# Expert tail of a graph-transformer layer: transposes two tiles ahead in other PSUM banks, row loads six ahead

### What does this kernel compute?

```python
xn = _layernorm(x, axis=-1)
# 53,125 weighted edges, 3,125 nodes, 256 features
msgs = edge_weight[:, None] * xn[src]
agg = segment_sum(msgs, dst, num_segments=3125)
gnn = relu(((1 + eps) * xn + agg) @ w1 + b1) @ w2 + b2
x = x + gnn + linear_attention(xn)          # 8 heads
# mixture of 8 experts, the best 2 per node
u = layernorm(x) * gamma + beta
top_vals, top_idx = top_k(u @ Wr + br, 2)
for e in range(8):
    y_e = gelu(u @ W1[e] + b1[e]) @ W2[e] + b2[e]      # 256 -> 512 -> 256
    y = y + y_e * w_full[..., e, None]
return x + y
```

### What was edited?

The constant `GA`, by how many tiles the row loads run ahead, goes from 4 to 6 in all chunks. `DEEP_FROM` is the second tile of the tail, 48. From it on, the transposes of tile k + 2 follow the first layer of tile k, in banks 6 and 7 by turns, and from tile 50 on the second-layer sums alternate between banks 0 and 3. `xfTe` still has two buffers. The head of the last chunk transposes two tiles, and TensorE waits at tile 48 for the last edge sum.

```diff
-        GA, WA = 4, 3
+        GA, WA = 6, 3
...
+        TAIL_TILES = [item[1] for item in TAIL if item[0] == "tile"]
+        DEEP_FROM = TAIL_TILES[1]
+        def turn_bank(k):
+            return bank[6 + k % 2] if k > DEEP_FROM else bank[0]
+        def sum_bank(k):
+            return bank[0] if k > DEEP_FROM + 1 and k % 2 else bank[3]
+        def turns_in(k):
+            last = T0[chunk_of(k) + 1]
+            if k < DEEP_FROM:
+                ahead = [k + 1]
+            else:
+                ahead = [k + 1, k + 2] if k == DEEP_FROM else [k + 2]
+            return [n for n in ahead if n < last]
+        def head_turns(c):
+            return [T0[c], T0[c] + 1] if T0[c] > DEEP_FROM else [T0[c]]
...
 # VectorE: evac_xfT, evac_y, head, tile
-                    ins = dve.tensor_scalar(xfTe[:, k % 2, c, :], bank[0][:, c * P:(c + 1) * P], gammaT[:, c:c + 1],
+                    ins = dve.tensor_scalar(xfTe[:, k % 2, c, :], turn_bank(k)[:, c * P:(c + 1) * P], gammaT[:, c:c + 1],
-                dve.tensor_tensor(ye[:, k % 2, :], bank[3][:, 0:D], b2e[:, bass.ds(e, 1), :].rearrange("p a d -> p (a d)"),
+                dve.tensor_tensor(ye[:, k % 2, :], sum_bank(k)[:, 0:D], b2e[:, bass.ds(e, 1), :].rearrange("p a d -> p (a d)"),
-                evac_xfT(T0[c])
+                for n in head_turns(c):
+                    evac_xfT(n)
-                if k + 1 < T0[c + 1]:
-                    evac_xfT(k + 1)
+                for n in turns_in(k):
+                    evac_xfT(n)
 # TensorE: u_transposes
-                wait_from(pe, xfTe_ready, k)
+                wait_from(pe, xfTe_ready, k if not used or k <= DEEP_FROM else max(k - 1, DEEP_FROM + 1))
-                    ins = pe.transpose(bank[0][:, c * P:(c + 1) * P], ue[:, k % UE, c * P:(c + 1) * P], ident[:])
+                    ins = pe.transpose(turn_bank(k)[:, c * P:(c + 1) * P], ue[:, k % UE, c * P:(c + 1) * P], ident[:])
 # TensorE: second_layer
-                wait_from(pe, ye_ready, k)
+                wait_from(pe, ye_ready, k - 1 if used and k > DEEP_FROM + 2 else k)
-                    ins = pe.matmul(bank[3][:, 0:D], hT[:, k % 2, m, :], w2e[:, bass.ds(e, 1), m, :].rearrange("p a d -> p (a d)"),
+                    ins = pe.matmul(sum_bank(k)[:, 0:D], hT[:, k % 2, m, :], w2e[:, bass.ds(e, 1), m, :].rearrange("p a d -> p (a d)"),
 # TensorE: head, tile
-                u_transposes(T0[c])
+                for n in head_turns(c):
+                    u_transposes(n)
+                if k == DEEP_FROM:
+                    pe.wait_ge(group_added, NG)
-                    if not final:
-                        u_transposes(k + 1)
+                    for n in turns_in(k):
+                        u_transposes(n)
...
```

More of the change, by code:

```diff
@@ L1542, in tile @@
                     first_layer(k, used=False)
-                    u_transposes(k + 1, used=is_sure(k + 1))
+                    for n in turns_in(k):
+                        u_transposes(n, used=is_sure(n))
                     if not first:
```

### What did one profiled run look like?

The page is one execution under the profiler, slowest core; times in us unless marked ns, Lnnn a source line. Parts: engine busy times, 40 slices in busy tenths (PEclk is TensorE's granted clock), DMA queues, the critical chain, the costliest instruction groups (busy, mean ns, idle before and its releaser), DMA issues.

```text
span 826.1 us, 12616 instructions
## 1 busy us (share of the span) xinstructions
PE 585.6 (71%) x3330; PEld 453.4 (55%) x3330; DVE 355.8 (43%) x1269; ACT 170.0 (21%) x467; POOL 505.7 (61%) x557
## 2 busy tenths in 40 slices
PE   1946758757750679688757997798769778679970
PEld 1833436524520458566545775566548676569950
DVE  5685355424531234436613434345522154725222
ACT  1341100001100212323111222123112333313220
POOL 2157777777777777777777777777773720523004
PEclk9967969969665689997886999797899998969995
DMA  8699365333334766754348867654377742669723
GB/s 223 211 353 370 109 230 184 103 107 104 107 100 116 255 214 208 231 179 138 112 117 278 270 191 222 200 158 118 93 242 231 226 129 84 179 224 282 245 65 101
DMA packets 91957, 150.94 MB, mean 183 GB/s; under 512 B 18163, under 2 KB 57129, under 8 KB 91746
## 3 DMA queue, kind: packets, MB, share of 16 engines
q0 software_dynamic: 28768, 67.57, 27.7%
q1 hardware_dynamic: 51346, 71.52, 27.2%
q10 hardware_dynamic: 11760, 10.87, 4.1%
HBM read 116.60 MB, written 33.25 MB: 181 GB/s over the span
## 4 chain that ended last, share of the span: by engine, by line
POOL 44%; PE 25%; issue 17%; DVE 6%; DMA 5%; ACT 1%; SPq 1%; ACTq 1%; DVEq 0%; POOLq 0%
POOL ring L708 21%; POOL xnT L708 17%; PE bank L1490 8%; PE bank L1502 7%; POOL place_rows L735 6%; PE bank L1358 2%; PE bank L1254 2%; DMA ring<-in_edge_weight 2%; PE bank L1398 1%; DMA shared<-in_W 1%; PE bank L1406 1%; PE bank L1478 1%; DMA ring<-xn_rows,srct 1%; DVE xnT L975 1%; DMA ring<-y_rows,backi 1%
## 5 line engine op out<-in xcount | busy, mean ns | idle before, releaser
L708 POOL DMA_INDIRECT ring<-xn_rows,srct x224 | 212.0, 946 | 105.5 <-issue 67.6
L708 POOL DMA_INDIRECT xnT<-xn_rows,srct x192 | 181.9, 948 | 58.5 <-issue 58.5
L996 DVE TENSOR_SCALAR onehot<-iotaP,rel,wt 128x64 f32<-128x64 f32 x416 | 100.5, 341 | 166.6 <-PE bank L1358 166.4
L1490 PE MATMUL bank<-xfTe,shared 128*128 128x128 f32 x1056 | 140.8, 291 | 17.9 <-DVE xfTe L1183 11.7
L1490 PEld LDWEIGHTS bank<-xfTe,shared 128*128 128x128 f32 x1056 | 136.9, 206 | 23.8 <-DVE xfTe L1183 14.1
L1502 PE MATMUL bank<-w2e,hT 128*128 x528 | 136.1, 404 | 16.0 <-ACT hT L877 7.4
L877 ACT ACTIVATE hT<-bank,b1T 128x128 f32<-128x128 f32 x312 | 89.0, 368 | 185.8 <-PE bank L1490 178.2
L1358 PE MATMUL bank<-ring,onehot 128*64 128x256 f32 x448 | 76.0, 498 | 68.8 <-DMA ring<-xn_rows,srct 51.6
L1502 PEld LDWEIGHTS bank<-w2e,hT 128*128 128x128 f32 x528 | 101.1, 202 | 33.2 <-issue 20.8
L1183 DVE TENSOR_SCALAR xfTe<-bank,gammaT,betaT 128x128 f32<-128x128 f32 x156 | 56.8, 405 | 100.3 <-PE bank L1478 95.3
L1358 PEld LDWEIGHTS bank<-ring,onehot 128*64 128x64 f32 x448 | 39.4, 174 | 97.4 <-DMA ring<-xn_rows,srct 57.3
(11 more groups left out here) (168 smaller groups left out, 515.3 us busy)
## 6 DMA issues: line engine op xcount, KB each, us to landing
shared<-in_W SPq DMA_DIRECT2D x66, 512.0 KB, 5.2
ue<-place_rows SPq DMA_DIRECT2D x78, 128.0 KB, 3.9
y_rows<-ye ACTq DMA_DIRECT2D x78, 128.0 KB
place_rows<-zeros SPq DMA_DIRECT2D x2, 2688.0 KB, 23.2
w2e<-in_W SPq DMA_DIRECT2D x1, 4096.0 KB, 18.3
ring<-xn_rows,srct POOLq DMA_INDIRECT x224
xnT<-xn_rows,srct POOLq DMA_INDIRECT x192
out<-xres SPq DMA_DIRECT2D x25, 112.0 KB
```

The costliest lines, as they stand in the source:

```text
L708: pool.indirect_dma_start(out=msg_at(r * RT + j), out_offset=None, in_=xn_rows, in_offset=bass.IndirectOffsetOnAxis(ap=at(j), axis=0)).the ...
L996: ins = dve.tensor_scalar(onehot[:, k % 2 * RT + j, :], iotaP[0:LANES, 0:W], rel_flat[:, bass.ds(t + j, 1)], wt[:, bass.ds(t + j, 1)], ALU ...
L1490: ins = pe.matmul(bank[1 + k % 2][:, m * P:(m + 1) * P], w1s[:, k % S4, c, m * P:(m + 1) * P], xfTe[:, k % 2, c, :], start=(c == 0), stop= ...
```

### How long did it take before?

| | us |
|---|---|
| median of 3 runs | 829.75 (828.48 to 831.29) |
| the profiled execution's own time | 827.9 |
| span of its profile | 826.1 |
| TensorE busy | 585.6 (71%) |
| VectorE busy | 355.8 (43%) |
| GpSimd busy | 505.7 (61%) |

### What was predicted before the run?

Bound before the last chunk by TensorE and VectorE waiting in turns, then by a full TensorE. Gains of 3.3, about 1 and 0.9 us less 0.5 made about 5: 829.75 to 824.75, rounded to 824.5 us; 819 to 829.5 for 8 in 10.

### What happened to the run time?

Change in run time: -0.5%.

| | before | after |
|---|---|---|
| median, first comparison (22 runs each), us | 830.55 | 826.38 |
| ratio, 95% interval | | 0.995 (0.9933 to 0.9968) |
| second comparison (29 and 12 runs), us | 829.66 | 828.96 |
| ratio, 95% interval | | 0.9983 (0.9956 to 1.0011) |
| span of the profile, us | 826.1 | 822.2 |

The first comparison is the result: 4.2 us faster. The kernel was compared once more beside the experiments and came out 0.7 us faster there by the medians, 1.7 by the means. Over both, the means differ by 3.1 us, give or take 1.1 (34 runs after, 51 before). The single runs of one kernel spread by 2.6 us (standard deviation), which is nearly as large as the effect, so no single profile's span is evidence here.

The account below looks back on a forecast made before the run.

Parts of the forecast that it names:

- 0.9 us at the head of the last chunk: Last chunk's head: of the waits for VectorE's eviction, the 0.90 us one goes and counts; 1.8 us at the head stay.
- The slower kernel that the prediction warned of: TensorE idles longer for late weights, clock stays down: two more slow layers, 2 us late weights, no gain, 833 us.
- Transposes made earlier give nothing once the last chunk runs: Last chunk: TensorE is busy 19.59 of 20 us, its layers and transposes following without a gap, so no gain.
- 3.3 us ahead of the logits, counted fully: While chunk 3 is routed: the first layer's 3.34 us wait for eviction of its transposes goes, 3.3 us gained.
- About 1 us of the waits at tile 55 and for `ye`: While chunk 3 is routed: of waits of 1.90 us (eviction) and 1.4 us (`ye`), only about 1 us reaches the end.
- This chain: From 700 to 720 us: VectorE is busy 16.31 of 20 us, in order; SyncE's weight loads stand behind stores awaiting it.
- 0.5 us off for the row loads at the last head: Last chunk's head: two more row loads stand ahead of the first weights and cost 0.5 us.

### Why was the prediction right in sum, and which of its steps missed?

The prediction was 824.5 us, 5 us faster; the kernel measured 826.38 against 830.55 us, 4.2 us faster, and 3.1 ± 1.1 us over all comparisons. The cause of the gain is the transposes two ahead. With the row loads put back to four ahead and the transposes kept, the kernel took 826.57 us against 829.54. The change was also taken apart into three parts, rows six ahead, two ahead while the last chunk is routed, and two ahead in the last chunk and its head, and timed in all eight combinations. A fit of one term for each part to these 180 runs gives 3.9 ± 1.2 us for the two parts of the transposes together.

What they do is seen in the traces; there are eleven, of the kernel before, of the changed kernel twice, and of eight variants. VectorE evicts a tile's transposes before its routing work, so TensorE doesn't stand still at the head of the next tile: its wait for `xfTe` in the last 150 us fell from 9.6 to 1.4 us. But the waits that the profile lists for TensorE there fell only from 27.0 to 25.5 us in all, as most of the time is then waited for in another place.

That the sum came close is in part luck. Its terms were 3.3 and 1 us for the routing, 0.9 us at the head of the last chunk and 0.5 us taken off for the row loads, 4.7 us in all, which was taken as 5 and then as 5.25. By the fit the routing gives 1.6 ± 1.0 us, the last chunk with its head 2.3 ± 1.0, and the row loads cost 1.2 ± 1.0, a gain of 2.8 ± 1.0 in all: the first was counted far too high, and the second too low. The split is not firm. Without the 6 runs of one of the eight kernels (two ahead during routing only, rows four ahead) it is 0.8 ± 1.1, 2.8 ± 1.0 and 0.9 ± 1.0 us. The slower kernel that the prediction warned of is misadded too: its terms, two layers slower by 1.7 us and 2 us of late weights, give 835 us and not 833.

**"Transposes made earlier give nothing once the last chunk runs" held in the traces.** TensorE was busy 19.59 of 20 us there before and 19.54 after. The chunk is not full to its end: TensorE's last 20 us hold waits of 5.5 us before and 5.6 us after. But nothing is gained there either. From the first layer of tile 62 to the end it takes 85.2 us by the mean of the four profiles that are one ahead in that chunk, and 85.4 us by the mean of the seven profiles that are two ahead.

**0.9 us at the head of the last chunk: held in the traces, larger in the times.** From the end of tile 61's first layer to the start of 62's it took 1.12 us before and 0.06 after, and 1.1 to 1.3 us against 0.06 to 0.22 in all eleven profiles. The second set of transposes cost nothing: from the last second layer of chunk 2 to the first layer of 61 it is 2.25 us in both. The times give 2.3 ± 1.0 us for this part, whose lower edge is 1.3. What gives the rest, if it isn't chance, no trace shows, as the stretch behind tile 62 doesn't differ; this stays open.

**"3.3 us ahead of the logits, counted fully" missed: it is 0.6 to 0.7 us at equal clock.** Tile 50's first layer did lose its wait of 3.34 us. But the second layer of tile 49 then waited 2.52 us for its gelu, as ScalarE had the roots of the layer norm, which wait for VectorE, ahead of it in its list, and a table load between:

```profile
672.29 0.21 ACT L860 ACTIVATE sd<-veps 125x5 f32<-125x5 f32 x1 [0.86 <-DVE veps L1116]
672.99 1.28 ACT L898 ACT_TABLE_LOAD   x1 [0.49 <-issue]
674.28 0.37 ACT L898 ACTIVATE hT<-bank,b1T 128x128 f32<-128x128 f32 x1
```

Counted from the first matmul of the last chunk's `z`, the transposes ahead of the logits came after 26.8 us before and 24.7 after. These 2.1 us are mostly clock, and the luck of this pair: tile 50's first layer took 3.07 us before and 1.95 after. In the profile after, tile 49's second layer ran fast:

```profile
676.53 1.99 PE L1524 MATMUL bank<-w2e,hT 128*128 x8 [2.52 <-ACT hT L898]
```

In a second profile of the same changed kernel it ran slow, and the stretch took 26.1 us:

```profile
679.26 3.49 PE L1524 MATMUL bank<-w2e,hT 128*128 x8 [2.51 <-ACT hT L898]
```

All eleven profiles fall into these two kinds. Where nothing in this stretch runs slow it is 25.2 to 25.3 us with the transposes one ahead and 24.6 to 24.7 with two; where the layer of tile 50 (one ahead) or of tile 49 (two ahead) runs slow it is 26.8 and 26.0 to 26.1. So the 3.3 us less the new wait leave 0.6 to 0.7 us. The Trainium skill (ScalarE: Activation LUTs, What ACT_TABLE_LOAD costs) puts the load at 1283 ns, the same for every table set; the trace agrees with 1.28 us. It also states a drain of about 1380 ns with each switch, which no row here shows by itself.

**"About 1 us of the waits at tile 55 and for `ye`" is not found on top of that.** The expert slots of the last chunk (`backi`) were known 46.2 to 48.3 us after `z` in the four profiles that are one ahead during routing and 44.8 to 46.4 us in the seven that are two ahead: by the means 2.3 us sooner with rows four ahead and 0.6 with six. At tile 60's first layer, compared in the same way, 0.8 and 0.7 us are left of the 4.3 us that the prediction had for the whole routing. Three things stand in the way. Tile 56 waits 2.55 us for the gelu, behind another table load. It then runs its first layer at the lower clock level, 1.2 GHz (granted clock 0.53): 3.4 to 3.7 us in five of the seven profiles that are two ahead during routing, against 2.05 us in three of the four that are one ahead. The Trainium skill (TensorE: Matmul & The Clock Gate, What's actually happening) has the idle engine's clock gated to 1.2 GHz, and the trace agrees as to the order of events: the wait of 2.55 us and then the slow layer. It doesn't follow each time: in the other two of the seven this layer took 2.02 us behind waits of 1.87 and 2.66 us. And tile 60 waits for weights. SyncE issues them at 717.87 us, behind eight stores that wait for VectorE:

```profile
706.51 10.04 SPq L664 DMA_DIRECT2D out<-xres  x8
717.87 0.42 SPq L640 DMA_DIRECT2D shared<-in_W  x1
718.34 3.52 SPq L664 DMA_DIRECT2D out<-xres  x8
```

This chain was named beforehand; the clock was named only as the way to a slower kernel.

**"0.5 us off for the row loads at the last head" had the right sign by the fit, the wrong place and less than half the size.** At the head of the last chunk the weights weren't the last to come. In the traces the cost lies some 115 us earlier, at the head of chunk 2, which the prediction left out, as it starts at tile 48. There six row loads instead of four delay tile 40 by 1.3 us, from 7.8 to 9.1 us after the first row load by the means of four and six profiles. Issuing the first weights ahead of the last two row loads left 8.7 us, and tile 41 then waited 1.53 us for its weights. That points to the two loads themselves more than to their order, but it is one profile. In all, from the last gather of edge rows to `z` of the last chunk it takes 28.4 us with four rows ahead (26.9 to 29.3) and 32.1 with six (29.6 to 35.9), 3.7 us more, with more layers at the lower clock among them. From there to tile 60 it takes 72.4 and 70.0 us (2.4 us less; a wait of 2.0 to 2.7 us for tile 60's rows is gone there). That nets 1.3 us, near the fit's 1.2; with ranges as wide as these the nearness proves little.

**The second sum bank** was credited with the wait of 1.4 us for `ye`. With one bank again a wait of 1.17 us came back and the time did not rise beyond the noise: 0.9977 of the kernel before, beside 0.9983 with both banks. And the waits for `ye` in the last 150 us didn't go with the second bank; they rose from 1.4 to 5.9 us.

### What carries over to other kernels?

A wait taken from TensorE is worth only what the next in-order list lets through: look, tile by tile, at where ScalarE's and SyncE's next item for that tile stands before counting it. Here 3.3 us taken away brought a new wait of 2.5 us. Deeper prefetch can cost at every place where it starts, so price it at each head of a stage and not only where it is meant to help. Compare two profiles only after looking at the granted clock of the same layers in both: here it made 0.6 us look like 2.1. And where single runs spread as much as the effect, build the combinations and take each part's effect from all of them: one pair alone would have called the routing part worthless (1.0024) or the whole gain (0.9935). Then see whether the parts add up, and whether one small set of runs carries the answer.

### What did the runs show of the hardware?

The moment at which TensorE's clock falls is not the kernel's alone. Two profiles of one and the same kernel have the same wait ahead of tile 49's second layer (2.52 and 2.51 us); in the first it then ran at granted clock 1.00 in 1.99 us, in the second at 0.55 in 3.49 us. In all seven profiles with two ahead during routing the wait is 2.5 us, and the layer took 1.99 us in three of them and 3.4 to 3.6 us in four. The first layer of tile 61 shows it too: in the seven profiles with the last chunk two ahead it has a wait of 1.4 to 2.2 us ahead of it, and took 2.05 us in two of them and 3.0 to 3.8 us in five. Each such slow layer costs 1 to 1.8 us. How much of the spread of single runs they make is not shown. The stretch from tile 62's first layer to the end varies as well: 82.2 to 88.0 us over the eleven profiles, and 84.9 and 82.3 us in the two profiles of the same kernel.
